# A decoder block on eight cores: eight buffers of exponentials, and a new order of the work around the self-attention loop

## The chip, the cores and the metric

The kernel runs on the 8 cores of one Trainium2 chip, the same program on each. Every core computes one of the 8 sequences of the batch, and no core talks to another. The time of an execution is that of the slowest core, in device microseconds; the number given for a kernel is the median of its runs.

A core has five engines that run their own instruction lists and wait for each other through counting semaphores: TensorE (PE) multiplies matrices into PSUM, VectorE (DVE) and ScalarE (ACT) compute elementwise and reduce, GpSimd (POOL) does the same more slowly and only from SBUF, and SyncE (SP) issues most of the DMA transfers. Each engine works through its list in order: an instruction that waits holds up all that stand behind it.

## The reference

The reference is one decoder block on x of 8 x 512 x 512 (batch, sequence, width), in three stages, each with a layer norm in front and a residual behind.

```
x = x + self_attention(layernorm(x))        # 16 heads of 32, 8 key heads, rotary, causal + block mask as max(.,.), softmax, wo
x = x + cross_attention(layernorm(x), ctx)  # 64 context rows, low-rank queries and keys, rotary part, window mask by token, softmax, W_o
x = x + ffn(layernorm(x))                   # Hadamard rotation, 8-bit activations, ternary weights: silu(gate) * up, then down
```

For the ternary weights of the last stage each matrix W (gate, up, down, 2048 x 512) is replaced by round(W / s) clipped to -1, 0, 1, times s, with s the mean of |W|. That needs, per matrix, a pass for the signs, a pass for the sum of absolute values, and a pass that compares with half of the mean.

## The kernel before

All of it is one program per core with hand-written lists for the five engines. Large tiles share SBUF by hand: `place` puts a tile at a byte offset of a room that an earlier tile has left.

**Ahead of the loop.** Queries and keys are projected, rotated and stacked. Then 32 jobs (`scores_for_max`, L494) compute scores whose row maxima VectorE takes (`maximum`, L1170); the list BESIDE (L43) names the small work that TensorE does beside each job, among it the first four of eight output products (`values_to_outputs`, L465), at jobs 20, 23, 26 and 29, which ScalarE copies out of PSUM (`copy_out`, L858). Jobs 30 and 31 have only warm-up matmuls beside them. Behind its loop over the 32 jobs ScalarE does the first pass over a quarter of the gate weights: `signs` (L874) and `sums` (L880).

**The scoring loop.** For a group c of four heads and a key tile, `scores` (L512) makes 128 x 1024 scores in a pair of PSUM banks, and `exponentials(j)` (L904, 32 of them, j = 0 to 31) writes their exponentials to `pt[j % 6]`, six buffers. `weigh(c, kt)` (L525) multiplies two buffers with the values. The sums over the key tiles are made by two engines: GpSimd adds the even exponentials of a group (`sum_probabilities`, L1574 to L1586), VectorE the odd ones (L1188 to L1200), into `psum`; sum n covers exponentials 4n to 4n+3, with one addition for even n and two for odd n. `denominators(c)` (L542) sums over partitions with a matmul with ones. `normalise_heads(c)` on VectorE takes the reciprocal (L1209) and the product (L1211), which also frees the bank that `weigh(c + 2, 0)` takes. The last group's denominators come in three parts, without a seventh pair of sums.

A buffer is written again only when the product and the sum that read it are done: exponential j waits for `pv` and for `low_sum` or `high_sum` of exponential j - 6.

Into this loop other work is woven, by lists at L55 to L62: output products 4 to 7 behind the steps of OUTPUTS_AT on TensorE, copied by ScalarE three exponentials later; the sign and sum passes over the other three quarters of the gate weights on ScalarE (SIGNS_AT, SUMS_AT); on VectorE the threshold of the gate weights and the comparing passes `ternary(0, quarter)` (L1144). The weights come through one buffer, `wst`, whose quarters are loaded again (`load_ffn` on SP) when the comparing pass over the matrix before is done.

**Behind the loop.** TensorE projects the heads out (`project_out`, L551), VectorE adds the residual (L1423), takes statistics and normalises (L1111, with `rstd` from GpSimd's `rsqrt`, L1529). The normalised rows are transposed (L379), copied by ScalarE to `xT` (`evacuate_xt`, L862), and multiplied to the latent queries (`latent_queries`, L567). ScalarE's list in front of that copy: the passes over two quarters of the up weights, the rounded copies of wqr (L1036) and the passes over a third quarter. GpSimd's list: the low parts of wqr (L1598), then rsqrt for the four row tiles. From there on the cross attention and the last stage follow; the change leaves them alone.

## Time and profile before

| | |
|---|---|
| median of 3 runs | 338.3 us (337.83 to 353.8) |
| profiled execution | 340.14 us |
| span of its slowest core | 338.0 us |
| spans of the 8 cores | 330.2 to 338.0 us |
| busy: PE, DVE, ACT, POOL | 87%, 79%, 48%, 40% of the span |
| instructions of core 0 | 5111 |
| DMA | 34.83 MB per core, mean 103 GB/s |

The span runs from a core's first instruction to its last. Busy shares are means over stages with different limits, so the sections below go by stretches. A matmul in fp32 shows as more than one instruction, so a weigh step, which issues four, is eight in the trace.

### The profile page before, as it was taken

The page shows a single profiled execution, that of the slowest core. Times are in us where ns is not written, and L with a number is a line of the kernel's source. Part 1 is how long each engine was busy: PE and PEld are TensorE (multiplying, and loading weights), DVE is VectorE, ACT ScalarE, POOL GpSimd, SP SyncE. Part 2 cuts the span into 40 slices and gives each one's busy share as a digit, 9 for nine tenths or more (in the row PEclk, how much of TensorE's full clock was granted, in tenths as well). Part 3 has the DMA queues.
Part 4 walks back from the last instruction along what each step waited for, and adds up shares of the span by engine and source line. Part 5 has one row for each costly group of instructions (what it writes and reads, how often), then busy time and mean ns, then how long its engine had stood idle before and what let it go on. Part 6 is the DMA issues. An engine that isn't in the chain of part 4 may idle for free.

```text
span 338.0 us, 5111 instructions; the slowest of 8 cores (330.2 to 338.0 us)
## 1 busy us (share of the span) xinstructions
PE 295.1 (87%) x2032; PEld 221.3 (65%) x2032; DVE 267.2 (79%) x358; ACT 161.3 (48%) x198; POOL 135.6 (40%) x102
## 2 busy tenths in 40 slices
PE   6999989698897987896799999989998859786895
PEld 6888979554322322242699989878897859774662
DVE  2588479899365778891866998989889999999962
ACT  1621411024999945748186454551453331635461
POOL 2288000000355472206355953251009297949300
PEclk9799999989799797999699999999999977898999
DMA  7999999947970034074030630300000000000001
GB/s 152 318 294 197 154 206 151 261 167 251 303 243 0 0 85 153 15 217 186 2 124 2 248 127 0 126 0 0 2 3 0 3 2 0 2 2 31 0 33 62
DMA packets 17511, 34.83 MB, mean 103 GB/s; under 512 B 2160, under 2 KB 6768, under 8 KB 16208
## 3 DMA queue, kind: packets, MB, share of 16 engines
q1 hardware_dynamic: 16960, 33.46, 36.3%
q0 software_dynamic: 528, 1.05, 1.1%
q8 instruction: 16, 0.26, 0.3%
q14 instruction: 7, 0.06, 0.1%
HBM read 28.67 MB, written 1.05 MB: 88 GB/s over the span
## 4 chain that ended last, share of the span: by engine, by line
PE 37%; DVE 28%; issue 10%; DMA 8%; ACT 7%; SPq 6%; POOL 2%; ACTq 0%; DVEq 0%
SPq L293 5%; DMA qs<-parts 4%; PE ps L575 4%; PE ps L577 4%; PE ps L576 4%; PE ps L567 3%; ACT pt L904 2%; DVE hid_b L1328 2%; DVE sg L1305 2%; DVE gmax L1344 2%; PE ps L494 2%; DVE hid L1316 2%; DMA wst<-in_upT 2%; PE ps L512 2%; PE ps L396 2%
## 5 line engine op out<-in xcount | busy, mean ns | idle before, releaser
L1170 DVE TENSOR_REDUCE negmax<-ps 128x2 f32<-128x1024 f32 x32 | 37.6, 1219 | 8.5 <-PE ps L494 7.5
L1586 POOL TENSOR_TENSOR psum<-pt,pt 128x1024 f32<-128x1024 f32 x4 | 9.5, 2378 | 73.1 <-ACT pt L904 55.2
L904 ACT ACTIVATE pt<-ps 128x1024 f32<-128x1024 f32 x32 | 31.8, 1039 | 10.5 <-PE ps L512 4.7
L512 PE MATMUL ps<-qs,ks 98*128 98x512 f32 x64 | 23.2, 472 | 9.0 <-ACT pt L904 7.4
L512 PEld LDWEIGHTS ps<-qs,ks 98*128 98x128 f32 x64 | 11.5, 212 | 26.7 <-ACT pt L904 22.4
L494 PE MATMUL ps<-ks,qs 96*128 96x512 f32 x64 | 24.3, 465 | 4.8 <-DMA qs<-parts 3.8
L1209 DVE RECIPROCAL rcp<-ps 128x512 f32<-128x512 f32 x4 | 13.4, 3357 | 12.5 <-PE ps L542 10.9
L671 PE MATMUL ps<-fqT,gate_w 128*128 128x128 bf16 x256 | 19.5, 237 | 4.4 <-DVE sg L1305 4.3
L880 ACT ACTIVATE wst<-wst 128x2048 f32<-128x2048 f32 x12 | 23.1, 1926 | 0.3
L686 PE MATMUL ps<-had_sb,hid 128*128 128x128 f32 x128 | 17.7, 296 | 4.8 <-ACT fv L960 2.6
L950 ACT ACTIVATE sgate<-sg 128x512 f32<-128x512 f32 x16 | 10.0, 631 | 24.5 <-DVE sg L1305 24.5
L671 PEld LDWEIGHTS ps<-fqT,gate_w 128*128 128x128 fp8e4 x256 | 17.2, 108 | 5.8 <-issue 5.7
L686 PEld LDWEIGHTS ps<-had_sb,hid 128*128 128x128 f32 x128 | 16.4, 208 | 6.2 <-ACT fv L960 3.1
L525 PE MATMUL ps<-pt,vw 128*32 128x512 f32 x128 | 19.4, 682 | 0.0
L671 PE MATMUL ps<-fqT,up_w 128*128 128x128 bf16 x256 | 19.1, 234 | 0.0
L1598 POOL TENSOR_TENSOR vp_lo<-vp,vp_hi 128x512 fp32r<-128x512 f32 x8 | 17.1, 2170 | 4.1 <-ACT vp_hi L1051 4.1
L671 PEld LDWEIGHTS ps<-fqT,up_w 128*128 128x128 fp8e4 x256 | 17.1, 107 | 0.0
L1612 POOL TENSOR_TENSOR ex<-ex,xrec 128x1024 f32<-128x1024 f32 x4 | 9.5, 2390 | 18.9 <-DVE xrec L1262 18.9
L1630 POOL TENSOR_TENSOR hid_b<-hid 128x512 f32<-128x512 f32 x8 | 14.3, 1789 | 6.2 <-DVE hid L1316 5.9
L494 PEld LDWEIGHTS ps<-ks,qs 96*128 96x128 f32 x64 | 10.4, 199 | 8.7 <-issue 5.4
L1641 POOL TENSOR_TENSOR hid<-hid_b 128x1024 f32<-128x1024 f32 x4 | 9.4, 2348 | 15.7 <-DVE hid_b L1328 15.7
L711 PE MATMUL ps<-down_w,f2qT 128*128 128x512 fp8e4 x64 | 14.6, 379 | 0.7 <-DVE f2qT L1374 0.4
(188 smaller groups left out, 822.2 us busy)
## 6 DMA issues: line engine op xcount, KB each, us to landing
wox_sb<-in_wox SPq DMA_DIRECT2D x8, 512.0 KB, 12.0
wst<-in_gateT SPq DMA_DIRECT2D x4, 1024.0 KB, 13.0
wst<-in_upT SPq DMA_DIRECT2D x4, 1024.0 KB, 5.5
wst<-in_downT SPq DMA_DIRECT2D x4, 1024.0 KB, 5.0
qs<-parts SPq DMA_DIRECT2D x24, 128.0 KB, 10.4
wuqT_sb<-in_wuqT SPq DMA_DIRECT2D x1, 1536.0 KB, 15.9
ks<-parts SPq DMA_DIRECT2D x12, 128.0 KB, 9.8
xcur<-in_x SPq DMA_DIRECT2D x4, 256.0 KB, 5.5
```

The costliest lines, as they stand in the source:

```text
L293: sp.dma_start(dst[r0:r0 + 16, :, :].bitcast(F32), parts_of[j][src, 2 * kind + odd, :].bitcast(F32)).then_inc(sems[done], 16)
L494: mm = pe.matmul(ps[:, b0 + u, :], qs[0:96, h + u, t * P:(t + 1) * P], ks[0:96, h // 2, :], start=True, stop=True)
L512: mm = pe.matmul(ps[:, b0 + u, :], ks[0:98, pair, kt * P:(kt + 1) * P], qs[0:98, 2 * pair + u, :], start=True, stop=True)
L525: mm = pe.matmul(ps[HD * strip:HD * (strip + 1), b, :], vw[:, kt, g * HD:(g + 1) * HD], pt[(8 * c + 2 * kt + strip // 2) % 6][:, 512 * (st ...
L671: mm = pe.matmul(ps[:, b, u * P:(u + 1) * P], w[:, c, f:f + P], fqT[:, t % 2, c, :], start=c == 0, stop=c == KC - 1)
L686: mm = pe.matmul(ps[:, b, u * P:(u + 1) * P], hid[t % 3][:, 4 * g + u, :], had_sb[:, 0, 0:P].bitcast(F32), start=True, stop=True)
L711: mm = pe.matmul(ps[:, DOWN_BANK[t], :], f2qT[:, k, :], down_w[:, k, :], start=k == 0, stop=k == FC - 1)
L880: act.activation(wst[:, cols], wst[:, cols], ACT.Abs, accum_out=wabs[:, n, quarter:quarter + 1]).then_inc(sems["wabs"], 1)
L904: act.activation(pt[j % 6][:, :], ps[:, b0:b0 + 2, :].rearrange("p b q -> p (b q)"), ACT.Exp, scale=SELF_SCALE).then_inc(sems["probs"], 1)
L1170: dve.tensor_reduce(negmax[:, t, h:h + 2], ps[:, b0:b0 + 2, :], AX.X, ALU.max, negate=True).then_inc(sems["smax"], 1)
L1598: pool.tensor_tensor(to, whole, hi.bitcast(F32), ALU.subtract).then_inc(sems[name + "_lo"], 1)
L1630: step(pool.tensor_tensor(b[:, :, 0, :], a[:, :, 0, :], a[:, :, 1, :], ALU.add))
```

## The change

1. The exponentials get eight buffers instead of six. Their places change, and two tiles of W_o (wox 4 and 5) move to places that are free later, so SP waits before it loads them, and loads wdq, which takes the place of one of them, behind the fifth output product. ScalarE waits for the end of the loop before it writes the signs of the up weights, whose tile two of the buffers now cover.
2. VectorE sums before it takes the reciprocal of the group before, and the first two comparing passes move.
3. Output products 4 to 7 are copied by VectorE.
4. The first sign and sum passes are written into ScalarE's list at jobs 30 and 31, and the others in the loop come earlier.
5. Behind the loop wqr is rounded ahead of the second quarter of the up weights, and GpSimd takes rsqrt for two row tiles ahead of wqr's low parts.

```
-SIGNS_AT = [3, 8, 12]
-SUMS_AT = [7, 11, 15]
+SIGNS_AT = [3, 7, 11]
+SUMS_AT = [5, 9, 13]
...
-        pt = [place(f"pt{n}", [P, 1024], F32, A_P + 4096 * n if n < 4 else A_W + 8192 + 4096 * (n - 4)) for n in range(6)]
+        pt = [place(f"pt{n}", [P, 1024], F32, (A_P, A_P + 8192, A_UP, A_W + 8192)[n // 2] + 4096 * (n % 2)) for n in range(8)]
...
-        wox_sb = [place(f"wox_sb{n}", [P, 2, D], F32, (A_P, A_P + 8192, A_UP, A_ROT)[n // 2] + 4096 * (n % 2))
-                  for n in range(HP)]
+        wox_sb = [place(f"wox_sb{n}", [P, 2, D], F32, at) for n, at in enumerate(
+            (A_P, A_P + 4096, A_P + 8192, A_P + 12288, A_ROPE, A_XT + 4096, A_ROT, A_ROT + 4096))]
...
+            sp.wait_ge(sems["rope_m"], 12)
             load_wox(4)
+            sp.wait_ge(sems["v_ps"], NT)
             load_wox(5)
...
             load("in_wo", (wo_sb[:, :, :], wo.rearrange("(c p) n -> p c n", p=P)))
+            sp.wait_ge(sems["vo_ps"], 5)
             load("in_wdq", (wdq_sb[:, :, :], wdq.rearrange("(c p) n -> p c n", p=P)))
             rows_of_maxima(1)
...
-                if j >= 6:
-
-                    act.wait_ge(sems["pv"], (j - 6) // 2 + 1)
-                    act.wait_ge(sems["high_sum" if j % 2 else "low_sum"], (j - 6) // 4 + 1)
+                if j >= 8:
+
+                    act.wait_ge(sems["pv"], (j - 8) // 2 + 1)
+                    act.wait_ge(sems["high_sum" if j % 2 else "low_sum"], (j - 8) // 4 + 1)
...
                 if n == 21:
                     maxima(0)
-            signs_and_sums(0, 0)
+                elif n == 30:
+                    signs(0, 0)
+                elif n == 31:
+                    sums(0, 0)
             for j in range(2 * H):
                 exponentials(j)
                 if j == MAXIMA_AT + 3:
                     maxima(1)
-                if j - 3 in OUTPUTS_AT:
-                    p = 4 + OUTPUTS_AT.index(j - 3)
-                    copy_out("vo", p + 1, vp[:, p, :], 1)
-                elif j in SIGNS_AT:
+                if j in SIGNS_AT:
                     signs(0, 1 + SIGNS_AT.index(j))
                 elif j in SUMS_AT:
                     sums(0, 1 + SUMS_AT.index(j))
+            act.wait_ge(sems["pv"], 4 * KC)
+            act.wait_ge(sems["den"], KC)
             signs_and_sums(1, 0)
-            signs_and_sums(1, 1)
             act.wait_ge(sems["in_wqr"], 32)
             for m in range(2):
                 act.copy(wqr_hi[m][:, :], (wqr0, wqr1)[m][:, :]).then_inc(sems["wqr_hi"], 1)
+            signs_and_sums(1, 1)
             signs_and_sums(1, 2)
...
+            def copy_outputs(p):
+
+                dve.wait_ge(sems["vo_ps"], p + 1)
+                dve.tensor_copy(vp[:, p, :], ps[:, 1, :]).then_inc(sems["vo"], 1)
...
             for n in range(2 * KC - 1):
+                if n == 4:
+                    thresholds(0)
+                    ternary(0, 0)
+                sum_probabilities(n)
+                if n < 4:
+                    copy_outputs(4 + n)
+                elif n == 5:
+                    ternary(0, 1)
                 if n and n % 2 == 0:
                     normalise_heads(n // 2 - 1)
-                if n == 4:
-                    thresholds(0)
-                sum_probabilities(n)
-                if n in (4, 6):
-                    ternary(0, n // 2 - 2)
             normalise_heads(KC - 1)
             ternary(0, 2)
...
+            rsqrt(4)
+            rsqrt(5)
             for m in range(2):
                 low_parts(m, wqr_lo[m][:, :], (wqr0, wqr1)[m][:, :], wqr_hi[m][:, :], "wqr")
-            for t in range(NT):
-                rsqrt(4 + t)
+            rsqrt(6)
+            rsqrt(7)
```

The other hunks replace `% 6` by `% 8` where the buffers are read.

## Rows read from the trace of the kernel before

**Rows 1.** Spans of three cores, with the mean granted TensorE clock.

```profile
core 0: 338.0 us, clock 0.943
...
core 4: 336.1 us, clock 0.949
...
core 7: 336.2 us, clock 0.938
```

**Rows 2.** Timeline of TensorE, core 0: start, duration, instructions merged, idle before.

```profile
118.82 1.04 PE L542 MATMUL ps<-psum,ones 128*32 128x512 f32 x8
...
128.05 0.73 PE L512 MATMUL ps<-qs,ks 98*128 98x512 f32 x2 [2.90 <-ACT pt L904]
...
133.84 1.07 PE L542 MATMUL ps<-psum,ones 128*32 128x512 f32 x8 [0.40 <-DVE psum L1191]
...
140.38 1.07 PE L542 MATMUL ps<-psum,ones 128*32 128x512 f32 x8 [1.06 <-DVE psum L1200]
...
142.96 1.07 PE L542 MATMUL ps<-pt,ones 128*32 128x512 f32 x8
143.95 14.00 PE L551 MATMUL ps<-wo_sb,aT 128*128 128x512 f32 x32
...
164.46 6.18 PE L567 MATMUL ps<-xT,wdq_sb 128*96 128x128 f32 x32
```

**Rows 3.** Timeline of TensorE on core 4 (first two), then on core 7.

```profile
144.83 14.00 PE L551 MATMUL ps<-wo_sb,aT 128*128 128x512 f32 x32
163.00 3.66 PE L567 MATMUL ps<-xT,wdq_sb 128*96 128x128 f32 x32
...
142.94 14.00 PE L551 MATMUL ps<-wo_sb,aT 128*128 128x512 f32 x32
162.22 4.95 PE L567 MATMUL ps<-xT,wdq_sb 128*96 128x128 f32 x32
```

**Rows 4.** Busy us of PE, PEld, DVE, ACT, POOL; then granted clock, DMA share, GB/s.

```profile
160.00:170.00 10.00, 7.04 (x36) 6.87 (x37) 7.20 (x11) 1.87 (x5) 3.18 (x7) 0.66 0.08 11
```

**Rows 5.** Timeline of ScalarE in the scoring loop, core 0.

```profile
94.49 0.59 ACT L858 COPY vp<-ps 128x512 f32<-128x512 f32 x1 [0.54 <-PE ps L465]
...
126.97 2.87 ACT L904 ACTIVATE pt<-ps 128x1024 f32<-128x1024 f32 x3 [3.05 <-DVE psum L1200]
```

**Rows 6.** Timeline of VectorE in the scoring loop, core 0; last, its sums grouped (min/median/max ns).

```profile
119.98 3.36 DVE L1209 RECIPROCAL rcp<-ps 128x512 f32<-128x512 f32 x1 [3.92 <-PE ps L542]
123.38 0.69 DVE L1211 TENSOR_TENSOR aT<-ps,rcp 128x512 f32<-128x512 f32 x1
...
124.54 2.32 DVE L1200 TENSOR_TENSOR psum<-pt,pt 128x1024 f32<-128x1024 f32 x1
126.78 4.45 DVE L1144 SCALAR_TENSOR_TENSOR gate_w<-wst,wthr,gate_w 128x2048 fp8e4<-128x2048 f32 x1
...
140.15 2.35 DVE L1144 SCALAR_TENSOR_TENSOR gate_w<-wst,wthr,gate_w 128x2048 fp8e4<-128x2048 f32 x1
...
L1188 DVE TENSOR_TENSOR psum<-psum,pt x3: 1212/1224/2580, 93.5 to 131.2; 128x1024 f32<-128x1024 f32 x3
```

**Rows 7.** Timeline of GpSimd in the scoring loop, core 0.

```profile
120.04 2.38 POOL L1586 TENSOR_TENSOR psum<-pt,pt 128x1024 f32<-128x1024 f32 x1 [5.06 <-PE ps L542]
...
125.91 3.17 POOL L1577 TENSOR_TENSOR psum<-psum,pt 128x1024 f32<-128x1024 f32 x1
```

**Rows 8.** Timeline of ScalarE behind the loop, core 0.

```profile
156.56 1.91 ACT L874 ACTIVATE up_w<-wst 128x2048 fp8e4<-128x2048 f32 x1 [0.97 <-DMA wst<-in_upT]
```

**Rows 9.** Timelines of GpSimd and of VectorE behind the loop, core 0.

```profile
154.72 4.67 POOL L1598 TENSOR_TENSOR wqr_lo<-wqr,wqr_hi 96x1024 fp32r<-96x1024 f32 x2 [17.26 <-ACT wqr_hi L1036]
...
160.30 0.55 DVE L1111 TENSOR_SCALAR xn<-xcur,mv,rstd 128x512 f32<-128x512 f32 x1 [6.76 <-POOL rstd L1529]
```

**Rows 10.** DMA issues: tile, count, KB each, median us from issue to landing.

```profile
wst<-in_upT SPq DMA_DIRECT2D x4, 1024.0 KB, 5.5
...
wqr<-in_wqr SPq DMA_DIRECT2D x2, 384.0 KB, 7.0
```

More of the change, by code:

```diff
@@ L525, in weigh @@
                     mm = pe.matmul(ps[HD * strip:HD * (strip + 1), b, :], vw[:, kt, g * HD:(g + 1) * HD],
-                                   pt[(8 * c + 2 * kt + strip // 2) % 6][:, 512 * (strip % 2):512 * (strip % 2) + 512],
+                                   pt[(8 * c + 2 * kt + strip // 2) % 8][:, 512 * (strip % 2):512 * (strip % 2) + 512],
                                    start=kt == 0, stop=kt == NT - 1, tile_position=(0, HD * strip))
@@ L540, in denominators @@
                     cols = slice(512 * (strip % 2), 512 * (strip % 2) + 512)
-                    p = pt[(8 * c + 2 * part + 2 + strip // 2) % 6][:, cols] if part else psum[:, strip // 2, cols]
+                    p = pt[(8 * c + 2 * part + 2 + strip // 2) % 8][:, cols] if part else psum[:, strip // 2, cols]
                     mm = pe.matmul(ps[HD * strip:HD * (strip + 1), b, :], ones[:, 0:HD], p, start=part == 0,
@@ L898, in exponentials @@
                 act.wait_ge(sems["st_ps"], j + 1)
-                if j >= 6:
-                    act.wait_ge(sems["pv"], (j - 6) // 2 + 1)
-                    act.wait_ge(sems["high_sum" if j % 2 else "low_sum"], (j - 6) // 4 + 1)
+                if j >= 8:
+                    act.wait_ge(sems["pv"], (j - 8) // 2 + 1)
+                    act.wait_ge(sems["high_sum" if j % 2 else "low_sum"], (j - 8) // 4 + 1)
                 b0 = 2 + 2 * (j % 2)
-                act.activation(pt[j % 6][:, :], ps[:, b0:b0 + 2, :].rearrange("p b q -> p (b q)"), ACT.Exp,
+                act.activation(pt[j % 8][:, :], ps[:, b0:b0 + 2, :].rearrange("p b q -> p (b q)"), ACT.Exp,
                                scale=SELF_SCALE).then_inc(sems["probs"], 1)
@@ L1181, in sum_probabilities @@
             def sum_probabilities(n):
-                first, second = (pt[(4 * n + m) % 6][:, :] for m in (1, 3))
+                first, second = (pt[(4 * n + m) % 8][:, :] for m in (1, 3))
                 total = psum[:, 1, :]
@@ L1567, in sum_probabilities @@
             def sum_probabilities(n):
-                first, second = (pt[(4 * n + m) % 6][:, :] for m in (0, 2))
+                first, second = (pt[(4 * n + m) % 8][:, :] for m in (0, 2))
                 total = psum[:, 0, :]
```

## The prediction

> **What bounds the kernel now.** I read the spans of the cores first, because the time is that of the slowest: core 0 ends at 338.0, cores 4 and 7 at 336.1 and 336.2 [rows 1]. The profiled execution took 340.14 us, 2.1 more than its span; the median of the three runs, 338.3, is 1.8 below that execution. I work out a difference on the spans and take it from 338.3.
>
> Next I look for the place from which the rest follows as one block. The first projection onto the latent queries (L567) starts at 164.46 on core 0, 163.00 on core 4 and 162.22 on core 7 [rows 2, 3]. From there to the end of the span it is 173.5, 173.1 and 174.0 us. The three agree within 0.9, although L567 itself took 6.18, 3.66 and 4.95: on core 0 the granted clock over that stretch was 0.66 on average, so part of it ran at 1.2 instead of 2.4 GHz [rows 4]. So the end is set by when L567 starts, and all that the change touches lies ahead of that. (Only rsqrt(6) and (7) lie behind it; GpSimd's low parts, in front of them, are then over before L567 starts.)
>
> Two stretches lead there. First the scoring loop, from the first exponential to the last denominator at 144.03 (142.96 + 1.07) [rows 2]. No engine is full in it: TensorE waits for ScalarE (2.90 before the scores at 128.05), ScalarE waits 3.05 for VectorE's sum (126.97) [rows 2, 5], and that sum stands behind a reciprocal of 3.36 (119.98) and then waits for GpSimd [rows 6]. Second, what lies between the output projection (L551, from 143.95) and L567: 20.5 us on core 0, 18.2 on core 4, 19.3 on core 7 [rows 2, 3], of which the projection is 14.0. The remainder is a queue: GpSimd's low parts of wqr take 4.67 from 154.72, once ScalarE has made the high parts, rsqrt stands behind them, and the normalisation on VectorE waits 6.76 until 160.30 [rows 9].
>
> **Costs that are nothing.** The first sign and sum pass "beside the last scoring jobs": in ScalarE's program these two come right after the copy of job 29 before and after, since jobs 30 and 31 hold no ScalarE work. Same order, same waits, 0. The loads of wox 4 and 5 wait for the last rotation and the fourth value product; SP reaches them behind the rows of the maxima, which need job 21, while the values stand beside job 7. wdq is issued after the fifth output product instead of before the loop, and the second rows of maxima stand behind that one issue; they are read by scores 16, six pairs of exponentials later, and wdq by L567. If that cover went, an issue would cost what such a load takes to land, some 5 to 7 us [rows 10].
>
> **The loop, front half** (first exponential to the end of denominators(1), 118.82 + 1.04 = 119.86; call that end D). ScalarE loses four copies of 0.59 and a wait of 0.54 for a product: at most 2.9 [rows 5]. VectorE gains four; its nearest row, a product from PSUM, is 0.69 [rows 6], so between 0.59 and 0.69 each; I take 0.69, and it has idle time between sums. (The Trainium skill, VectorE: DVE Perf Modes, The TRN2 errata, prices a PSUM read higher on VectorE: 120 + 512 cycles at 0.96 GHz, 0.66 us, against 172 + 512 at 1.2 GHz, 0.57, for ScalarE; by it the four would be 2.6, by my row 2.8. It speaks against the move, by 0.1 each.) But the third sum pass (taken as 1.91, as a sign pass [rows 8]) now stands ahead of exponential 14, and stood behind 15, so the exponentials that feed the fourth sum gain almost nothing; and normalise_heads(0), 3.36 + 0.69, moves from in front of VectorE's third sum to in front of its fourth. If GpSimd gets one turn more at the shared port there, that is +2.4 (a sum of 2.38) [rows 7]. Range -2.9 to +2.4; I take **-0.5**, near zero, because what ScalarE saves is put back ahead of the same sum.
>
> **The loop, back half** (D to the last denominator: 144.03 - 119.86 = 24.2). Eight buffers make exponential 23 wait for the fourth sum, not the fifth, so the 3.05 goes. What is late next is a chain on VectorE. Two rules come from rows. An operation of VectorE with two SBUF inputs and one of GpSimd exclude each other: the sum at 124.54 took 2.32 where an undisturbed one takes 1.22, the ternary pass at 126.78 took 4.45 where 140.15 shows 2.35 [rows 6, 7]. And the one that has waited gets the port: GpSimd's sum, asked for at 125.91, ran ahead of the ternary pass, VectorE's next instruction. Replayed for the new order: GpSimd's fifth sum D+0.2 to 2.6; ternary(0,0) held until then, to 4.7; GpSimd, waiting since its DMA issue at about 3.6, takes 4.7 to 7.1; VectorE's fifth sum to 8.2; reciprocal and product to 12.3; sixth sum (two of 1.22, and handover) to 14.7. weigh(3, 0) waits for that product's bank, denominators(2) for the sixth sum: D+14.8, where before it was 133.84 - 119.86 = 14.0 [rows 2]. Then ternary(0,1) to 17.0, GpSimd's last sum to 19.4, VectorE's to 20.5; denominators(3) at 20.6, and 142.96 + 1.07 - 140.38 = 3.65 more: D+24.3. So **0**: the wait moves from the exponential to the bank of weigh(3, 0). If VectorE's sum goes directly behind its ternary pass, denominators(2) comes at D+13.3 and the end at D+22.7: -1.5. If GpSimd gets one more turn: +2.4. (The Trainium skill, SBUF — State Buffer, Who interferes with whom, says that whoever starts first holds the pair for the whole instruction; the trace agrees. It does not say who is next; if that is whoever issues back to back, the sum would be -1.5.)
>
> **From the loop to L567.** GpSimd does rsqrt(4) and (5) ahead of the low parts, so the 6.76 goes: VectorE is free from 153.5 (160.30 - 6.76) [rows 9], while the projection runs to 158. What is late next is ScalarE: the copy of xT stands behind signs_and_sums(1,2). Its load waits for ternary(0,2) on VectorE, behind the last reciprocal; it landed at 156.56, 12.6 after L551 began [rows 8], and nothing of the change moves it against L551. Two passes of 1.91, then a copy of 0.58: L567 at L551 + 17.1. Ahead of that, ScalarE now waits for the last denominators (from +0.1), one pass pair to +4.0, then wqr (two loads issued by +1.0): in time if they land within 5.7. Rows say 7.0, where a chunk of up was in flight with them (asked for after the ternary pass that ended at 142.5 [rows 6]), and 5.5 for a chunk of up [rows 10]; I take 5.5, since that chunk is now loaded earlier. With 7.0, L567 comes 1.0 to 1.3 later. So core 0 gains 3.4, core 4 1.1, core 7 2.2.
>
> **Sum.** Core 0: 338.0 - 0.5 - 3.4 = 334.1; core 4: 336.1 - 0.5 - 1.1 = 334.5; core 7: 333.5. Slowest 334.5, 3.5 below 338.0, so 334.8; I say **335.0**, since the slowest is picked out of eight that scatter.
>
> **Rivals.**
> *Buffers pay in full* (0.12): front -2.9, back -1.5. Core 4: 336.1 - 4.4 - 1.1 = 330.6, core 0 330.2; some 331. For it: ScalarE's wait of 3.05 is the longest of the back half. Against it: the port's order in the rows.
> *VectorE becomes the bound* (0.17, the slower side): ternary(0,0) ahead of the fifth sum hands GpSimd one more turn (2.4), and the same at sum four (2.4). Place: D+8.2. weigh(3, 0) has its bank at D+12.3, and waited until D+12.5 before, so every later turn shows in full. Core 0: 338.0 + 4.8 - 3.4 = 339.4, core 4 339.8: some 340. For it: VectorE was the last releaser in this half already. Against it: GpSimd's exponentials must be there in time twice.
> *wqr lands late* (0.12): +1.0 to 1.3, some 336.
> *It does less than it says* (0.14): the first gate pass is not moved, the loop gains nothing, TensorE's idle before L567 costs its clock again; 337 to 339.
> *The forecast* (0.45): 333 to 337.
>
> Range 331 to 340.5: it leaves out the better half of the first rival and the worse part of the second. A measurement of this kernel can tell about 2% (6.8 us) from no change: faster than 331.5 needs the first rival, 0.09; slower than 345.1 needs the second plus a late wqr and a slow clock, 0.05; within, 0.86.
>
> **What would show it.** Right: no wait of the exponentials for VectorE's fifth sum; weigh(3, 0) released by VectorE's product about 12 us after denominators(1); ternary(0,0) and the fifth sum stretched by GpSimd; normalisation without a wait of several us for rstd; xT copied right after the third pass over up; L567 17 us after L551 began, on every core. Wrong: denominators(2) within 13 us of denominators(1) (first rival) or later than 16 (second); ScalarE waiting for wqr; a distance from L567 to the end other than 173 to 174, which would break the first reading.

## The result, and the profile after

The changed kernel took 335.64 us, the median of 4 runs (333.16 to 339.36); the kernel before, on the same chip, 338.98. The ratio is 0.990, with a 95% interval of 0.985 to 0.995: 1% faster, which counts as no change at 2%. The forecast was 335.0, and "within 2%" had 0.86. (The medians are over all runs; executions in which one die ran at a lower clock are left out of the ratios and of the means over executions, e9 to e11 have too few others for a ratio, and the stretches of e10 are those of six cores.) The right sum does not show that its terms were right, so both kernels are cut into the same stretches: up to the first exponential; the front half, to the end of denominators(1); the back half, from there to the output projection, with what of it lies ahead of denominators(2); from the output projection to the latent queries; to the first gate product; and the rest. Means over the 8 cores of the profiled execution, us, here and for the kernels of the experiments:

| kernel | ratio to before [95%] | first exp. | front | (to den. 2) | back | stage | to gate | rest |
|---|---|---|---|---|---|---|---|---|
| before | 1 | 82.6 | 35.1 | 14.0 | 24.1 | 18.6 | 79.4 | 93.9 |
| after | 0.990 [0.985, 0.995] | 82.2 | 33.1 | 14.6 | 24.8 | 16.4 | 79.0 | 93.1 |
| e1 six buffers | 0.984 [0.976, 0.991] | 82.9 | 32.7 | 15.2 | 24.2 | 16.4 | 79.2 | 93.5 |
| e2 sums first | 0.978 [0.972, 0.984] | 82.2 | 33.3 | 11.0 | 22.8 | 16.9 | 78.9 | 92.7 |
| e3 old rsqrt | 0.990 [0.981, 0.999] | 82.4 | 33.5 | 14.6 | 25.4 | 16.4 | 78.6 | 93.7 |
| e4 ScalarE copies | 1.011 [1.004, 1.018] | 83.3 | 37.6 | 14.6 | 26.0 | 16.5 | 79.0 | 93.1 |
| e5 copies alone | 0.999 [0.993, 1.004] | 81.7 | 34.8 | 14.1 | 24.2 | 18.9 | 80.1 | 92.9 |
| e6 wqr first | 0.995 [0.990, 1.001] | 82.4 | 35.4 | 14.0 | 24.1 | 17.5 | 79.1 | 93.8 |
| e7 short addition | 0.982 [0.973, 0.991] | 82.0 | 32.9 | 12.5 | 23.2 | 16.6 | 79.0 | 93.3 |
| e8 product ahead | 0.984 [0.976, 0.992] | 81.3 | 33.1 | 11.0 | 21.4 | 19.5 | 79.8 | 93.1 |
| e9 copy first | none | 82.3 | 33.4 | 11.0 | 21.1 | 16.4 | 79.7 | 93.7 |
| e10 wqr early (6 cores) | none | 81.4 | 32.9 | 11.0 | 21.0 | 18.1 | 79.0 | 93.3 |
| e11 copies and lists | none | 82.5 | 33.7 | 14.3 | 24.4 | 18.8 | 79.7 | 93.3 |
| e12 up first | 0.983 [0.979, 0.987] | 82.7 | 33.5 | 11.0 | 20.8 | 16.2 | 82.3 | 94.0 |

The mean core lost 5.3 us in these two executions: 2.1 in the front half, 2.2 in the stage, 1.3 behind it, 0.5 ahead of the loop, and 0.7 were added in the back half. Over all executions compared the mean core went from 333.2 to 329.5 (32 and 3 executions), the slowest from 336.5 to 332.8. That is 3.6 and 3.7, near the 3.3 of the medians; the two profiled executions show 1.6 more on the mean core, 1.0 of it because the one of the kernel after is its shortest, so the stretches above are those of this pair and not of the median.

The spans by core of the kernel after, against [rows 1]:

```profile
core 0: 330.2 us, clock 0.948
...
core 3: 331.3 us, clock 0.947
core 4: 329.6 us, clock 0.953
...
core 7: 329.6 us, clock 0.953
```

Core 3 ends last because it starts last: 86.0 (first exponential) + 33.5 + 24.3 + 16.1 + 78.7 + 92.7 = 331.3. Its TensorE from denominators(1) on, against [rows 2]; columns are start, duration, instructions merged, idle before and what ended it:

```profile
118.47 1.04 PE L545 MATMUL ps<-psum,ones 128*32 128x512 f32 x8
...
128.74 1.02 PE L515 MATMUL ps<-qs,ks 98*128 98x512 f32 x2 [1.80 <-ACT pt L907]
131.60 1.93 PE L528 MATMUL ps<-pt,vw 128*32 128x512 f32 x8 [1.83 <-DVE aT L1221]
134.15 1.87 PE L545 MATMUL ps<-psum,ones 128*32 128x512 f32 x8 [0.62 <-DVE psum L1196]
...
143.81 14.00 PE L554 MATMUL ps<-wo_sb,aT 128*128 128x512 f32 x32
...
159.87 3.70 PE L570 MATMUL ps<-xT,wdq_sb 128*96 128x128 f32 x32 [0.56 <-ACT xT L865]
```

D, the end of denominators(1), is 119.51. The third row is weigh(3, 0), released by VectorE's product 12.1 behind D; denominators(2) starts at D+14.6, the projection at D+24.3, the latent queries 16.1 after it (and took 3.70, not 6.18). VectorE and GpSimd on the same core, against [rows 6, 7, 9]:

```profile
120.44 3.78 DVE L1149 SCALAR_TENSOR_TENSOR gate_w<-wst,wthr,gate_w 128x2048 fp8e4<-128x2048 f32 x1
124.14 3.41 DVE L1205 TENSOR_TENSOR psum<-pt,pt 128x1024 f32<-128x1024 f32 x1
...
130.85 0.69 DVE L1221 TENSOR_TENSOR aT<-ps,rcp 128x512 f32<-128x512 f32 x1
...
133.92 2.35 DVE L1149 SCALAR_TENSOR_TENSOR gate_w<-wst,wthr,gate_w 128x2048 fp8e4<-128x2048 f32 x1
136.19 1.22 DVE L1205 TENSOR_TENSOR psum<-pt,pt 128x1024 f32<-128x1024 f32 x1
...
153.33 0.53 DVE L1116 TENSOR_SCALAR xn<-xcur,mv,rstd 128x512 f32<-128x512 f32 x1
```

```profile
119.69 2.38 POOL L1599 TENSOR_TENSOR psum<-pt,pt 128x1024 f32<-128x1024 f32 x1 [4.40 <-PE ps L545]
...
123.04 3.43 POOL L1587 TENSOR_TENSOR psum<-psum,pt 128x1024 f32<-128x1024 f32 x1
...
136.20 3.45 POOL L1599 TENSOR_TENSOR psum<-pt,pt 128x1024 f32<-128x1024 f32 x1 [6.43 <-PE ps L545]
```

The ternary pass of 120.44 is stretched from 2.35 to 3.78 behind GpSimd's fifth sum; then GpSimd's next addition (asked for at 123.04) goes ahead of VectorE's fifth sum, which takes 3.41 for 1.23 of work. That is the alternation on which the forecast rested. ScalarE on the same core, against [rows 5, 8]:

```profile
127.67 1.94 ACT L907 ACTIVATE pt<-ps 128x1024 f32<-128x1024 f32 x2 [1.79 <-DVE psum L1205]
...
148.73 1.99 ACT L1040 CAST wqr_hi<-wqr 96x1024 fp32r<-96x1024 f32 x2 [0.79 <-DMA wqr<-in_wqr]
...
155.31 1.91 ACT L877 ACTIVATE up_w<-wst 128x2048 fp8e4<-128x2048 f32 x1 [0.74 <-DMA wst<-in_upT]
...
159.16 1.05 ACT L865 COPY xT<-ps 128x512 f32<-128x512 f32 x2
```

An exponential still waits for VectorE's fifth sum, one pair later than before and 1.79 instead of 3.05. The normalisation (153.33) waits no longer for rstd, and xT is copied right behind the third pass over up.

### The profile page after: what moved, and what is told of

It is laid out like the page before. It is cut to its first block, busy times and chain, and to the rows that moved or that the text cites. A ratio compares the mean times of both kernels' runs of the same rounds, so it can differ in the third digit from the quotient of the medians.

```text
span 331.3 us, 5110 instructions; the slowest of 8 cores (325.7 to 331.3 us)
## 1 busy us (share of the span) xinstructions
PE 293.4 (89%) x2032; PEld 217.7 (66%) x2032; DVE 269.5 (81%) x362; ACT 159.3 (48%) x194; POOL 137.7 (42%) x102
## 4 chain that ended last, share of the span: by engine, by line
PE 38%; DVE 29%; issue 11%; ACT 7%; SPq 7%; DMA 7%; ACTq 0%; POOL 0%; DVEq 0%
SPq L293 6%; PE ps L578 4%; PE ps L580 4%; PE ps L579 4%; DMA qs<-parts 3%; ACT pt L907 3%; PE ps L497 3%; DVE hid_b L1338 2%; PE ps L515 2%; PE ps L528 2%; DVE sg L1315 2%; DVE gmax L1354 2%; PE ps L570 2%; PE ps L399 2%; DVE hid L1326 2%
## 5 line engine op out<-in xcount | busy, mean ns | idle before, releaser
L1599 POOL TENSOR_TENSOR psum<-pt,pt 128x1024 f32<-128x1024 f32 x4 | 10.6, 2645 | 70.5 <-ACT pt L907 59.7
L497 PE MATMUL ps<-ks,qs 96*128 96x512 f32 x64 | 25.5, 485 | 4.1 <-DMA qs<-parts 4.1
L515 PEld LDWEIGHTS ps<-qs,ks 98*128 98x128 f32 x64 | 10.6, 200 | 24.4 <-ACT pt L907 17.3
L689 PE MATMUL ps<-had_sb,hid 128*128 128x128 f32 x128 | 18.1, 298 | 5.8 <-ACT fv L963 2.6
L674 PE MATMUL ps<-fqT,gate_w 128*128 128x128 bf16 x256 | 18.6, 230 | 4.5 <-DVE sg L1315 4.4
L689 PEld LDWEIGHTS ps<-had_sb,hid 128*128 128x128 f32 x128 | 16.6, 209 | 7.3 <-ACT fv L963 3.1
L674 PEld LDWEIGHTS ps<-fqT,gate_w 128*128 128x128 fp8e4 x256 | 16.4, 104 | 5.9 <-issue 5.8
L1611 POOL TENSOR_TENSOR vp_lo<-vp,vp_hi 128x512 fp32r<-128x512 f32 x8 | 17.1, 2177 | 4.5 <-ACT vp_hi L1056 4.5
L1540 POOL TENSOR_SCALAR vare<-mv 128x1 f32<-128x1 f32 x12 | 3.6, 298 | 36.3 <-DVE mv L1110 36.3
L674 PE MATMUL ps<-fqT,up_w 128*128 128x128 bf16 x256 | 18.3, 229 | 0.0
L1627 POOL TENSOR_TENSOR ex<-ex,xrec 128x1024 f32<-128x1024 f32 x4 | 9.5, 2392 | 18.8 <-DVE xrec L1272 18.8
L1645 POOL TENSOR_TENSOR hid_b<-hid 128x512 f32<-128x512 f32 x8 | 14.3, 1787 | 6.2 <-DVE hid L1326 5.9
L674 PEld LDWEIGHTS ps<-fqT,up_w 128*128 128x128 fp8e4 x256 | 16.4, 103 | 0.0
L497 PEld LDWEIGHTS ps<-ks,qs 96*128 96x128 f32 x64 | 11.1, 212 | 7.7 <-issue 5.9
L1205 DVE TENSOR_TENSOR psum<-pt,pt 128x1024 f32<-128x1024 f32 x4 | 9.4, 2344 | 8.4 <-ACT pt L907 8.4
```

The source lines that it names most:

```text
L497: mm = pe.matmul(ps[:, b0 + u, :], qs[0:96, h + u, t * P:(t + 1) * P], ks[0:96, h // 2, :], start=True, stop=True)
L515: mm = pe.matmul(ps[:, b0 + u, :], ks[0:98, pair, kt * P:(kt + 1) * P], qs[0:98, 2 * pair + u, :], start=True, stop=True)
L674: mm = pe.matmul(ps[:, b, u * P:(u + 1) * P], w[:, c, f:f + P], fqT[:, t % 2, c, :], start=c == 0, stop=c == KC - 1)
L689: mm = pe.matmul(ps[:, b, u * P:(u + 1) * P], hid[t % 3][:, 4 * g + u, :], had_sb[:, 0, 0:P].bitcast(F32), start=True, stop=True)
L1611: pool.tensor_tensor(to, whole, hi.bitcast(F32), ALU.subtract).then_inc(sems[name + "_lo"], 1)
L1645: step(pool.tensor_tensor(b[:, :, 0, :], a[:, :, 0, :], a[:, :, 1, :], ALU.add))
```

## The experiments

**e1: six buffers.** The changed kernel with its exponentials in six of the eight places.

```
-                if j >= 8:
+                if j >= 6:
...          and range(8) -> range(6), j - 8 -> j - 6, % 8 -> % 6 in every use of pt
```

> The changed kernel with six buffers of exponentials in place of eight, all else as changed. Theory (the port that VectorE and GpSimd share sets the back half of the scoring loop): the exponentials that gain by the two buffers only wait earlier, so denominators(2) stays 14 to 15 us behind denominators(1) and the time is the changed kernel's within 1.5 us either way (334 to 337). Rival (the buffers pay): exponential 23 waits for the fifth sum again, 3 us, and the time rises by 2 to 3 us (338).

Measured: 333.72 us, a little below the range expected, and back half 24.2 against 24.8. The rival falls: the time does not rise without the two buffers. The exponential waits longer for the sum (core 3, ScalarE):

```profile
123.41 1.94 ACT L907 ACTIVATE pt<-ps 128x1024 f32<-128x1024 f32 x2 [4.05 <-DVE psum L1205]
```

Those 4.05 lie beside VectorE's chain, which ends later. On the mean core denominators(2) comes 15.2 after denominators(1), 0.5 later than in the changed kernel, and the projection 0.7 earlier: a stretch in which TensorE is granted half the clock is over by D+15.0 on all 8 cores, where in the changed kernel it lasts to between D+16.2 and D+20.7. So the buffers are worth at most those 0.5, and that the projection comes earlier goes with the clock.

**e2: sums first.** VectorE makes its fifth and sixth sums ahead of the ternary passes.

```
                 if n == 4:
                     thresholds(0)
-                    ternary(0, 0)
                 sum_probabilities(n)
                 if n < 4:
                     copy_outputs(4 + n)
-                elif n == 5:
-                    ternary(0, 1)
+                elif n > 4:
+                    ternary(0, n - 5)
```

> The changed kernel with ternary(0,0) behind VectorE's sixth sum and ternary(0,1) behind its seventh, so that no comparing pass stands in front of a sum that the loop waits for. Theory: the fifth sum ends near D+3.8 (D: end of denominators(1)), the product that frees the bank near D+7.9, denominators(2) starts at D+10.5 to 11.5 instead of 14.6, the loop ends at D+20.5 to 21.5 instead of 24.3 to 25, and the time falls by 3 to 4 us (331.5 to 332.5). Rival (the loads of the up weights, which wait for these passes, or TensorE's clock take it back): denominators(2) moves, but the time by less than 1 us.

Measured: 331.57 us. Denominators(2) went from 14.6 to 11.0 after denominators(1), but the projection only from 24.8 to 22.8. What is late next stands on VectorE (core 3), and TensorE shows it:

```profile
129.70 1.22 DVE L1196 TENSOR_TENSOR psum<-psum,pt 128x1024 f32<-128x1024 f32 x1
...
134.24 4.47 DVE L1149 SCALAR_TENSOR_TENSOR gate_w<-wst,wthr,gate_w 128x2048 fp8e4<-128x2048 f32 x1
...
142.01 0.69 DVE L1221 TENSOR_TENSOR aT<-ps,rcp 128x512 f32<-128x512 f32 x1
```

```profile
131.07 1.89 PE L545 MATMUL ps<-psum,ones 128*32 128x512 f32 x8 [1.97 <-DVE psum L1196]
...
142.81 13.97 PE L554 MATMUL ps<-wo_sb,aT 128*128 128x512 f32 x32 [1.40 <-issue]
```

The projection starts 0.1 after the product that ends at 142.70, and that product stands behind a ternary pass held by GpSimd's last sum. (The row says "issue"; no released semaphore ends the wait in the trace, but the product is the input that came last.)

**e3: the old order of rsqrt.** GpSimd does the low parts of wqr first and rsqrt for all four tiles behind them, as before.

```
-            rsqrt(4)
-            rsqrt(5)
             ...low parts of wqr...
-            rsqrt(6)
-            rsqrt(7)
+            for t in range(NT):
+                rsqrt(4 + t)
```

> The changed kernel with GpSimd's old order: the low parts of wqr in front of all four rsqrt. Theory A (ScalarE's new order is what counts): wqr is rounded from L551 + 4.9 on, GpSimd's low parts end near L551 + 10.5, rsqrt for tiles 4 and 5 is ready before the projection ends at + 14, so L567 still starts 16 to 17 us after L551 and the time is the same within 0.5 us. Theory B (the order on GpSimd is what gave the 2 us behind the loop): L567 comes 18 us or more after L551 and the time rises by 1.5 to 2.5 us.

Measured: stage 16.4, 336.09 us, both as in the changed kernel. The first normalisation waits for rstd again, 2.4 to 3.5 us on the 8 cores, but beside ScalarE's third pass over up, and it costs nothing (core 1, VectorE):

```profile
152.00 0.55 DVE L1116 TENSOR_SCALAR xn<-xcur,mv,rstd 128x512 f32<-128x512 f32 x1 [2.40 <-POOL rstd L1542]
```

In this kernel GpSimd's new order is worth nothing; what shortened the stage is that ScalarE rounds wqr earlier, so that GpSimd's low parts are over in time.

**e4: copies on ScalarE.** Output products 4 to 7 are copied by ScalarE again, everything else as changed.

```
+                if j - 3 in OUTPUTS_AT:
+                    p = 4 + OUTPUTS_AT.index(j - 3)
+                    copy_out("vo", p + 1, vp[:, p, :], 1)
...
-                if n < 4:
-                    copy_outputs(4 + n)
```

> The changed kernel with output products 4 to 7 copied by ScalarE, behind exponentials 5, 9, 13 and 17, as before the change. Theory (ScalarE's list sets the front half): the front half, from the first exponential to the end of denominators(1), grows from 33.0 (mean of the cores) by 1 to 2 us, and the time by 0.5 to 1.5 us. Rival (VectorE and GpSimd set the front half too, by their sums): front half and time the same within 0.5 us.

Measured: 342.93 us; the front half 37.6 instead of 33.1. That is 4.6 for four copies of 0.59, more than the theory allowed. One thing that this run adds is of its own making: with the new lists three of the copies stand behind the same exponentials (5, 9 and 13) as a sum pass, which before the change none did. And TensorE's clock falls (core 1; columns: window, length, busy time of PE, PEld, DVE, ACT, POOL, granted clock, DMA share, GB/s):

```profile
105.00:111.80 6.80, 4.85 (x24) 1.51 (x24) 6.66 (x5) 6.80 (x8) 4.09 (x2) 1.00 0.00 0
111.80:115.20 3.40, 3.40 (x12) 0.30 (x4) 2.35 (x1) 1.03 (x2) 1.27 (x1) 0.50 0.00 0
```

ScalarE is full (6.80 of 6.80) and TensorE, which waits for it, is busy 4.85 of 6.80; then TensorE is granted half the clock, 1.2 GHz, and weigh and the output product there take 1.79 and 1.97 instead of 1.06 and 1.08. All 8 cores of e4 have such a stretch in the front half, and five have two: the front half took 36.4 on the mean of the three with one, 38.3 on the mean of the five with two. The kernels with the new lists and the copies on VectorE took 34.6 where they had one (table below). So at the same clock the copies cost some 1.8 here, and the other 2.8 go with the clock.

**e5: copies alone, and e11: copies and lists.** The kernel before, with the copies on VectorE; e11 in addition with the new lists of passes.

```
e5:  -                if j - 3 in OUTPUTS_AT:
     -                    p = 4 + OUTPUTS_AT.index(j - 3)
     -                    copy_out("vo", p + 1, vp[:, p, :], 1)
     ...
     +                if n < 4:
     +                    copy_outputs(4 + n)
e11: also SIGNS_AT = [3, 7, 11], SUMS_AT = [5, 9, 13]
```

> The kernel before, with one part of the change alone: VectorE, not ScalarE, copies the last four output products, each behind its sum of the same number. Six buffers, the old lists of passes, the old order everywhere else. Theory A (the copies were what filled ScalarE in the first half of the loop; with them back on ScalarE the front half became 4.6 us longer): the front half, 35.1 us on the mean of the cores before, comes down to between 30.5 and 33, the stage from the output projection to the latent queries stays at 18.6, the time is 334 to 336. Theory B (what the prediction said: at most 2.9, of which the sums give most back): front 34.0 to 35.1, time 337 to 338.5. Theory C (the half clock in the front half, not the copies, made the difference): front unchanged on the cores that still have a stretch at half clock.

> The kernel before with two parts of the change and nothing else: the four copies on VectorE and the new lists of passes. So far, on the mean of the cores, the front half takes 35.1 with the old lists and the copies on ScalarE, 34.8 with the old lists and the copies on VectorE, 37.6 with the new lists and the copies on ScalarE (eight buffers), 33.1 with the new lists and the copies on VectorE (eight buffers, all of the change). Theory A (the two pay only together, and nothing else in the change touches this half): front 32.7 to 33.5 here; back half 24.1 and stage 18.6 as before; time 335 to 337. Rival (the eight buffers, or the order of VectorE's product and sums, are needed too): front 34.5 or more, time 338.

Measured: e5 338.9 us, ratio 0.999, no gain. Its front half is 34.8 on the mean, but falls in two: 33.3 on the four cores without a stretch at half clock, 36.2 on the four with one. e11: 33.7 (33.2 on five cores without, 34.5 on three with); its one execution that can be compared took 336.85 us. So theory A of e11 holds roughly, theory B of e5 holds for the mean, and theory C names what divides the cores. Counted over the front halves of all profiled executions (of e10 the same six cores; every core also has a stretch at half clock that begins within 3 us of the first exponential, and only those that begin more than 10 us after it are counted):

| order of ScalarE in the front half | cores with a stretch at half clock | front, without | front, with |
|---|---|---|---|
| before and e6 | 14 of 16 | 34.0 | 35.4 |
| e5: copies gone, old lists | 4 of 8 | 33.3 | 36.2 |
| copies gone, new lists (after, e1 to e3, e7 to e12) | 18 of 78 | 32.8 | 34.6 |
| e4: copies back, new lists | 8 of 8 | none | 37.6 |

The same 14 us of core 7 in the kernel before (first two rows) and after, columns as above:

```profile
93.00:100.00 7.00, 5.34 (x28) 1.41 (x26) 2.93 (x2) 7.00 (x7) 2.40 (x1) 1.00 0.53 172
...
100.00:106.80 6.80, 6.41 (x22) 2.26 (x22) 1.48 (x1) 4.99 (x7) 1.44 (x1) 0.50 0.00 0
```

```profile
93.00:100.00 7.00, 6.66 (x40) 1.96 (x36) 3.41 (x3) 7.00 (x8) 2.38 (x1) 1.00 0.39 134
...
100.00:106.80 6.80, 6.25 (x35) 1.70 (x28) 5.07 (x3) 6.80 (x6) 4.78 (x2) 1.00 0.00 0
```

ScalarE is full in both from 93 to 100. Before, TensorE was busy 5.34 of 7.00 ahead of the fall to half clock; after, 6.66, and the clock stayed. In the stretch at half clock 22 matrix instructions were done in 6.8 us, against 35. No run changes the clock alone: that it falls because TensorE waits for a full ScalarE is read from these stretches and from the counts.

**e6: wqr first.** The kernel before, with wqr rounded ahead of the second pass over up, GpSimd's order the old one.

```
             signs_and_sums(1, 0)
-            signs_and_sums(1, 1)
             act.wait_ge(sems["in_wqr"], 32)
             ...rounding of wqr...
+            signs_and_sums(1, 1)
```

> The kernel before, with one other part alone: ScalarE rounds wqr ahead of the second pass over the second up matrix instead of behind it. GpSimd's order stays the old one. Theory A (ScalarE's order gives the whole gain of this stage, as the run with GpSimd's old order said): stage from output projection to latent queries 18.6 before, 16.4 to 17.2 here, the normalisation on VectorE waits no longer for rstd; time 336 to 337. Rival (both orders are needed, or the later pass now stands in front of the copy of xT): 18.0 or more, time unchanged at 338.

Measured: 337.56 us, stage 17.5, between theory A and the rival: half of the gain. Here wqr lands later: ScalarE rounds it 6.5 to 8.4 us after the projection began, in the changed kernel 4.9 to 5.9, and two pairs of passes stand behind it (core 1, ScalarE, then VectorE):

```profile
147.57 1.99 ACT L1035 CAST wqr_hi<-wqr 96x1024 fp32r<-96x1024 f32 x2 [5.25 <-DMA wqr<-in_wqr]
...
157.36 0.57 ACT L862 COPY xT<-ps 128x512 f32<-128x512 f32 x1
```

```profile
154.29 0.55 DVE L1111 TENSOR_SCALAR xn<-xcur,mv,rstd 128x512 f32<-128x512 f32 x1 [3.64 <-POOL rstd L1529]
```

The copy of xT (157.36) follows the third pass without a wait, on all 8 cores as in the changed kernel, only 0.9 later on the mean. The normalisation's wait for rstd lies beside the passes: by it the latent queries start 0.7 to 1.3 behind the copy's start instead of 0.7, which is 0.2 on the mean. So most of what is missing is the late wqr and not GpSimd's old order. SP had asked for the second quarter of up 2.1 us ahead of wqr here, 8 to 10 us ahead in the changed kernel, where VectorE's passes free its buffer sooner; e8 shows the same.

**e7: a short addition.** The first of GpSimd's two additions of its sixth sum runs over 32 of 1024 columns.

```
+                    cut = slice(0, 32) if n == 5 else slice(None)
-                    step(pool.tensor_tensor(total, total, first, ALU.add))
+                    step(pool.tensor_tensor(total[:, cut], total[:, cut], first[:, cut], ALU.add))
```

> The changed kernel, with the first of GpSimd's two additions of its sixth sum made over 32 of the 1024 columns (the rest of that sum is left out). It measures what the shared port costs in the back half. Theory A (the ternary pass ahead of VectorE's fifth sum waits for that port, and GpSimd's next turn runs before the sum): the stretch from the end of denominators(1) to denominators(2), 14.6 us in the changed kernel, comes down by 1.8 to 2.5, since GpSimd's turn of 2.4 to 3.4 is all but gone. Rival (VectorE's own work or TensorE's half clock sets it): 14.2 or more. Time: 333.5 to 335 by A, 335.6 by the rival.

Measured: 331.42 us, and denominators(2) at 12.5, 2.1 earlier, as theory A has it. VectorE's fifth sum, 3.41 in the changed kernel, is back to 1.27 (core 1):

```profile
114.99 3.78 DVE L1149 SCALAR_TENSOR_TENSOR gate_w<-wst,wthr,gate_w 128x2048 fp8e4<-128x2048 f32 x1
118.69 1.27 DVE L1205 TENSOR_TENSOR psum<-pt,pt 128x1024 f32<-128x1024 f32 x1
```

So GpSimd's turn ahead of the fifth sum costs 2.1 us on the way to denominators(2), and 1.6 of the back half (23.2 instead of 24.8).

**e8: product ahead, e9: copy first, e10: wqr early, e12: up first.** Four tries to take what e2 left. Each is written against e2 or the run named.

```
e8  (on e2): normalise_heads(2) ahead of ternary(0, 1) at n == 6
e9  (on e8): evacuate_xt(4), (5) ahead of signs_and_sums(1, 2)
e10 (on e8): six buffers in the new places; load of in_wqr ahead of load_ffn(1, (0, 1))
e12 (on e9): signs_and_sums(1, 1) ahead of the rounding of wqr
```

> The changed kernel with VectorE's sums ahead of its ternary passes, as in the run with sums first, and in addition the product of the third pair of heads ahead of the second ternary pass. Theory A (with the sums first, the projection waited for that product, which stood behind a ternary pass of 4.5 held by GpSimd's last sum): back half, 22.8 with the sums first alone, 21.0 to 21.8 here; time 329.5 to 331. Rival (the last sums on GpSimd and VectorE, or the last weights, set the start of the projection anyway): back 22.5 to 23, time 331 to 332, no better than the sums first alone; or the second ternary pass now comes so late that the third pass over up delays the latent queries, stage 17.5 or more instead of 16.9.

> The kernel of the run before with the product ahead, and ScalarE copies xT for the first two tiles ahead of its third pass over the second up matrix, no longer behind it. Theory A (the second stage grew to 19.5 there because wqr lands up to 11 us after the output projection began, and two passes of 3.83 and the copy of xT stand behind it on ScalarE): one pass less in that queue, stage 16.5 to 17.5 instead of 19.5, back half unchanged at 21.4, time 329 to 331. Rival (the half clock of TensorE at the projection, not ScalarE's queue, made the stage long; or the pass that is put later holds back the rounding of the latent queries by as much): stage plus the next stretch to the gate products together 98.5 to 99.3 as there, time 332.5 to 334.

> The same kernel with the product ahead, with six buffers of exponentials in the new places, which leaves the bytes of wqr free, and so with the load of wqr issued ahead of the first two quarters of the second up matrix instead of behind the last weights; ScalarE's order unchanged. Theory A (the landing of wqr is what is late): no wait of ScalarE for wqr any more; stage 16 to 17 instead of 19.5, back half 21.2 to 21.6, time 329 to 331. Rival (the up quarters land later by the time that wqr takes on the same queues, and ScalarE waits for these instead): stage 18 or more, time 332 to 334.

> The kernel of the run with the copy first, with the old order of ScalarE put back in one place: the second pass over the second up matrix ahead of the rounding of wqr, not behind it. With the back half short, ScalarE waited 2.6 to 9.1 us for wqr there, and the quarter for that pass had landed in the meantime. Theory A (wqr is late because the back half got shorter, so that the order which pays in the changed kernel costs here): stage 15.3 to 16.5 on every core instead of 15.3 to 19.3, back half 21.0 to 21.3, next stretch up to 80.2 because GpSimd's low parts and the last two normalisations come later; back half, stage and next stretch together 116 to 117 instead of 117.2; time 328.5 to 330.5, ratio to the kernel before 0.970 to 0.978. Rival (the low parts of wqr now end so late that what the stage gains is lost in the next stretch): the three together 117 to 118, time 330.5 to 332, ratio as with the sums first alone, 0.978.

Measured for e8: back half 21.4, as theory A has it, but stage 19.5, as the rival's second half has it, though for another reason: 333.33 us. SP asks for the second quarter of up and right behind it for wqr, and wqr lands late (core 4; SP's queue, ScalarE, TensorE):

```profile
136.54 0.81 SPq L264 DMA_DIRECT2D wqr<-in_wqr  x2
```

```profile
145.50 1.99 ACT L1040 CAST wqr_hi<-wqr 96x1024 fp32r<-96x1024 f32 x2 [6.81 <-DMA wqr<-in_wqr]
```

```profile
155.78 5.19 PE L570 MATMUL ps<-xT,wdq_sb 128*96 128x128 f32 x32 [5.15 <-ACT xT L865]
```

From the issue to its use 8.2 us, in front of two pairs of passes and the copy of xT; on the same core of the changed kernel it was 4.3 (issued by 142.97, used at 147.24). This is the forecast's rival "wqr lands late", which appears once the loop gets shorter.

Measured for e9: stage 16.4 and back half 21.1, together with the next stretch 117.2 where e2 has 118.6. Theory A of the stage holds; the time, 329.34 at the lowest and 338.82 in the median, settles nothing. For e10, whose 340.19 us settle nothing either: no wait for wqr any more, but stage 18.1, the rival's figure. Now ScalarE waits for up (core 4).

```profile
136.66 1.97 ACT L1040 CAST wqr_hi<-wqr 96x1024 fp32r<-96x1024 f32 x2
...
146.42 1.91 ACT L877 ACTIVATE up_w<-wst 128x2048 fp8e4<-128x2048 f32 x1 [2.51 <-DMA wst<-in_upT]
```

The rival's reason does not show. This third quarter comes into use 4.5 to 5.7 us after its issue, as in the changed kernel (4.5 to 5.9); but on five of the six cores it is asked for 8.2 to 8.9 us after the projection began instead of 6.9: its load waits for VectorE's last comparing pass, which ends later against the projection here.

Measured for e12: stage 16.2, as theory A has it, and yet 333.93 us: the next stretch grew to 82.3, more than the rival allowed (three stretches 119.4, not 117 to 118). On core 3 the second pass itself waits 5.73 for its quarter, wqr is rounded only behind it, and the low parts of wqr on GpSimd hold the last two normalisations:

```profile
145.53 1.91 ACT L877 ACTIVATE up_w<-wst 128x2048 fp8e4<-128x2048 f32 x1 [5.73 <-DMA wst<-in_upT]
```

```profile
156.04 0.55 DVE L1117 TENSOR_SCALAR xn<-xcur,mv,rstd 128x512 f32<-128x512 f32 x1 [4.31 <-POOL rstd L1544]
```

Of the versions with a ratio, e2 is the fastest, 0.978 [0.972, 0.984], ahead of the changed kernel (0.985 to 0.995) without overlap; e9 looks better by its stretches and was not settled.

## Why the prediction was right, and where it was not

**The back half: right, by its mechanism.** Forecast D+0.2 to 2.6 for GpSimd's fifth sum, ternary(0,0) to 4.7, GpSimd to 7.1, VectorE's fifth sum to 8.2, product to 12.3, denominators(2) at 14.8, projection at 24.3. Core 3 shows 2.6, 4.7, 7.0, 8.0, 12.0, 14.6 and 24.3. That the one who waits goes next is what the rows of core 3 show, and e7 gives the price of that turn. One step of the replay fell: at 136.19 and 136.20 VectorE and GpSimd asked within 0.01, VectorE's last sum ran at once (1.22) and GpSimd's was the one stretched (3.45); the forecast had it the other way round, and it did not matter, since TensorE's own work sets the end there. Not foreseen: the stretch at half clock in the wait for weigh(3, 0). Before, 7 of 8 cores had one that was over by D+13.3, and all 8 took 24.1. After, all 8 have one that reaches into what follows: the back half took 24.2 to 24.3 where it was over by D+16.3, 24.9 to 25.1 where by D+18.5, and 26.1 on core 4, where it lasted to D+20.7. So the term was +0.7 on the mean, not 0. On core 3:

```profile
122.00:129.00 7.00, 5.20 (x27) 1.84 (x27) 7.00 (x3) 4.67 (x6) 6.83 (x4) 1.00 0.86 238
129.00:135.80 6.80, 4.34 (x18) 0.47 (x17) 6.66 (x5) 1.63 (x2) 0.77 (x1) 0.50 0.16 65
```

The "no wait of the exponentials for the fifth sum" was wrong (1.79 remain), and e1, with 4.05, shows that it costs little or nothing.

**The front half: the term that was mis-sized.** Forecast -0.5, measured -2.1. The sentence that failed is "what ScalarE saves is put back ahead of the same sum". On cores without a counted stretch at half clock the front half went from 34.0 (1 core; 33.9 on the one of e6) to 32.9 (7 cores): -1.2, twice the forecast. The other 0.9 goes with the clock: 7 of 8 cores had such a stretch, longer by 1.2 on the mean, and 1 of 8 has one now. A row's duration times four could not contain that, and neither could the upper bound of 2.9, since e4 gave back 4.6. The lists of passes, which the forecast booked as a cost, are what lets the copies pay: the copies alone gave 0.3 on the mean core (e5), copies and lists 1.4 (e11), and all of the change without the copies took 2.5 (e4, with copies and sum passes at the same places). With the old lists the passes of 7 and 8, and of 11 and 12, stand on neighbouring exponentials. Of the remaining 0.7 between e11 and the whole change, two more cores with a stretch at half clock, each longer by 1.3 to 1.8, explain 0.3 to 0.5; the rest was not told apart.

**The stage: right in its size, and half right in its reason.** Forecast 17.1 on every core; measured 15.9 to 17.4, mean 16.4. Cores 0, 4 and 7 gained 3.7, 1.6 and 1.9 (forecast 3.4, 1.1, 2.2). What was late next is what the forecast named, the third pass over up and its load. But it credited the gain to GpSimd's order, which frees the normalisation; e3 takes that order back, the normalisation waits 2.4 to 3.5 again, and the stage is as short: ScalarE's order alone gives the gain here.

**"The rest follows as one block": broken.** From the latent queries to the end the kernel before took 173.1 to 174.0 on all 8 cores; after, 171.0 to 173.2. In the execution before, two terms that vary made up for each other, on all 8 cores; that they agreed was luck for this reading. The last of them, from the first gate product to the end, takes one of two values in every profiled execution: 92.6 to 92.8 on 66 cores, 94.3 to 94.5 on 46, of 112. Six of 8 cores had the long one before, two after, none in e2, six in e12. It goes with where the stretches at half clock fall: all 46 cores with the long one have a stretch that begins 75 to 77 us after the first gate product, and none of the 66 others has one there (on core 1 of the kernel after, 94.3, stretches begin at 264.5, 288.4 and 308.9; on core 3, 92.7, at 269.0, 286.0 and 303.1). What chooses between the two was not tested. The rest's 0.8 is therefore put down to no part of the change.

**The rivals.** "Buffers pay in full" fell with e1. "VectorE becomes the bound" had the right engine and one turn of GpSimd too many in its price; e2 shows that the order that it blamed does cost 2 us of the back half. "wqr lands late" did not come in the changed kernel (waits of 0.8 to 1.8 for it on the 8 cores) and came in e8. "The first gate pass is not moved" was true of its part: the copy of job 29 and the two passes start at 81.30, 81.78 and 83.73 on core 0 before, at 81.70, 82.18 and 84.13 on core 3 after, the same order at the same distances.

**The sum.** That 335.0 came so near to 335.64 is in part luck. Terms missed on opposite sides on the slowest core: the front half and the rest gave more, the back half less, and the core that ends last is chosen by its start (first exponentials at 80.2 to 85.6 before, 80.6 to 86.0 after), which the change does not touch.

## What to carry to other kernels

A small operation on the engine that TensorE waits for is worth more than its duration where the wait lets TensorE's clock fall: look at the granted clock of the stretch, core by core, before the durations are multiplied. A long wait in the trace is no gain until the next late thing is found (the buffers' wait of 3 to 4 us was worth 0.5 at most); where operations of two engines exclude each other, put the sum that others wait for ahead of the pass that nobody waits for, and then look for what has become late, here a product and a load.

## What was not expected of the hardware

- In the three front halves shown, the granted clock fell to half behind stretches in which TensorE was busy 5.34 of 7.00 us and 4.85 of 6.80, and stayed at 2.4 GHz behind one of 6.66 of 7.00. At half clock, 1.2 GHz, a weigh step took 1.79 to 1.93 instead of 1.06.
- The copy of 128 x 512 from PSUM took 0.69 on VectorE and 0.59 on ScalarE, as taken; that was not where its price lay.
- The same load of wqr came into use 4.3 us after its issue in the changed kernel, and 8.2 in e8, where a quarter of up had been asked for just ahead of it (core 4 of both).
